# One edge tile in 112 fetched row by row by SyncE and ScalarE in a graph-network kernel

**Profiler page.** One profiled execution on the slowest core, in us unless ns is written; L12 is line 12 of the kernel. 1 busy time (PEld: TensorE's weight loads), 2 busy tenths in 40 slices (PEclk: granted clock), 3 DMA queues, 4 the chain that ended last, 5 costly groups with the idle time before them and its releaser, 6 DMA issues. The chain is left out here.

```text
span 24896.6 us, 149884 instructions
## 1 busy us (share of the span) xinstructions
PE 2039.5 (8%) x9830; PEld 1634.6 (7%) x9830; DVE 8993.4 (36%) x32533; ACT 929.9 (4%) x1379; POOL 18456.2 (74%) x18343
## 2 busy tenths in 40 slices
PE   2002000000100021111111200100010010001001
PEld 2001000000100021111111200000010010001001
DVE  5333222222222356666666422222233323332333
ACT  0000000000000011111111000000000000000000
POOL 4777777777777778888888677777767767776775
PEclk9999999999999965555555555555555555555555
DMA  1111222222222144444444311111111111111111
GB/s 48 53 52 54 78 79 78 71 78 79 64 66 65 58 109 103 105 103 104 103 104 103 102 53 52 51 51 53 53 48 52 53 46 52 53 52 46 53 52 42
DMA packets 1126900, 1691.88 MB, mean 68 GB/s; under 512 B 388249, under 2 KB 607267, under 8 KB 1126672
## 3 DMA queue, kind: packets, MB, share of 16 engines
q0 software_dynamic: 763520, 710.75, 15.2%
q1 hardware_dynamic: 363328, 980.63, 10.5%
HBM read 842.35 MB, written 850.64 MB: 68 GB/s over the span
## 5 line engine op out<-in xcount | busy, mean ns | idle before, releaser
L469 POOL DMA_INDIRECT rows<-table,idx x14112 | 13345.4, 946 | 4884.9 <-issue 4657.1
L1192 DVE SCALAR_TENSOR_TENSOR rows<-rows,mask_g 128x64 f32<-128x64 f32 x14112 | 4018.6, 285 | 9231.5 <-DMA rows<-table,idx 7700.2
L524 POOL DMA_INDIRECT by_src<-big,add_idx x1568 | 2513.0, 1603 | 493.6 <-issue 471.8
L504 POOL DMA_INDIRECT rows<-table_s,idx x1568 | 1512.1, 964 | 478.4 <-issue 452.6
L1188 DVE TENSOR_TENSOR rows<-rows,edge_w 128x448 f32<-128x448 f32 (+1 forms) x1344 | 527.2, 392 | 3147.8 <-DMA rows<-table,idx 3123.1
L667 PE MATMUL ps_last<-rows,chain 128*128 128x64 f32 x18 | 6.2, 446 | 15922.2 <-DVEq L1205 15922.2
L493 POOL DMA_INDIRECT agg<-partial,nidx x882 | 862.1, 977 | 288.8 <-issue 245.5
L780 PE MATMUL ps_main<-big,own 128*128 128x128 f32 x3136 | 726.7, 426 | 4252.4 <-ACT big L920 4252.4
L667 PEld LDWEIGHTS ps_last<-rows,chain 128*128 128x128 f32 x18 | 4.5, 313 | 15923.7 <-DVEq L1205 15923.7
L780 PEld LDWEIGHTS ps_main<-big,own 128*128 128x128 f32 x3136 | 678.9, 328 | 4300.2 <-issue 4300.2
L834 ACT COPY carry_rows<-ps_last 128x64 f32<-128x64 f32 x9 | 1.9, 212 | 17926.3 <-PE ps_last L667 17926.3
(11 more groups left out here) (186 smaller groups left out, 4629.2 us busy)
## 6 DMA issues: line engine op xcount, KB each, us to landing
partial<-rows SPq DMA_DIRECT2D x1008, 448.0 KB, 2.7
rows<-table,idx POOLq DMA_INDIRECT x14112, 2.4
fill_t<-zeros SPq DMA_DIRECT2D x224, 448.0 KB, 3.7
big<-sorted_src_row SPq DMA_DIRECT2D x196, 512.0 KB
big<-fill_t SPq DMA_DIRECT2D x196, 512.0 KB
partial<-own SPq DMA_DIRECT2D x196, 512.0 KB, 2.8
table<-own SPq DMA_DIRECT2D x126, 224.0 KB, 1.9
by_src<-zeros SPq DMA_DIRECT2D x56, 448.0 KB, 3.7
```

The source lines that it names most:

```text
L469: pool.indirect_dma_start(out=rows[:, s, u * F:(u + 1) * F], out_offset=None, in_=table, in_offset=bass.IndirectOffsetOnAxis(ap=idx[:, s, ...
L504: pool.indirect_dma_start(out=rows_s[:, h, u * H:(u + 1) * H], out_offset=None, in_=table_s, in_offset=bass.IndirectOffsetOnAxis(ap=idx1[: ...
L524: pool.indirect_dma_start(out=by_src[u % K1], out_offset=bass.IndirectOffsetOnAxis(ap=add_idx[:, h, u:u + 1], axis=0), in_=merged[:, h, u ...
L1192: step.up(nc.vector.scalar_tensor_tensor(rows[:, s, u * F:(u + 1) * F], before, mask_g[:, s, u:u + 1], rows[:, s, u * F:(u + 1) * F], ALU. ...
```

**Starting point.**

| | us |
|---|---|
| median of 3 runs | 24,924.99 |
| profiled execution, its own time | 24,898.43 |
| its span in the profile | 24,896.6 |
| GpSimd busy | 18,456.2 (74%) |
| VectorE busy | 8,993.4 (36%) |
| TensorE busy, matmul | 2,039.5 (8%) |
| ScalarE busy | 929.9 (4%) |

**Computes.**

```
edge_index = stack([src, dst])            # 200,000 edges over 12,500 nodes, sorted by dst
x = layernorm(x + four_gcn_convs(x))      # phases 0 to 3 of the kernel
x = layernorm(x + edge_mlp(x))            # one layer with messages of each edge, both ways
x = layernorm(x + two_gcn_convs(x))       # phases 4 and 5
x = layernorm(x + three_gin_layers(x))    # phases 6 to 8
# a convolution, with h of 64 columns per node:
msg = h[src] * norm                       # GIN: x[src] * edge_atten
agg = segment_sum(msg, dst, n)
```

**Patch.** Of each pair of loop turns (eight groups, 112 tiles) the last tile of the last group is no longer gathered by GpSimd. SyncE fetches 64 of its rows and ScalarE the other 64, each row with a register load of the source index and a DMA of 256 bytes whose address comes from that register, into a buffer `fetched` that has a slice for each pair. SyncE issues 11, 11, 11, 11, 11 and 9 rows ahead of the first six stores of the eight; ScalarE loops over its rows alone. VectorE waits for eight semaphores of 16 rows each before it takes that tile. The loops of GpSimd and VectorE have half as many turns, each twice as long.

```diff
+PAIRS = TURNS // 2
+FETCH_SEMS = 8
+PER_SEM = P // FETCH_SEMS
+SP_ROWS = [11, 11, 11, 11, 11, 9, 0, 0]
...
+        def fetch_row(eng, k, i, p):
+            if p % PER_SEM == 0:
+
+                eng.wait_ge(fetch_in[p // PER_SEM], (i + PAIRS * k) * (16 * PER_SEM) + 16)
+            column = (i * (2 * S) + (2 * S - 1)) * U + (U - 1)
+            row = eng.value_load(src_idx_pad[p:p + 1, bass.ds(column, 1)], min_val=0, max_val=NPAD - 1)
+            eng.dma_start(fetched[p:p + 1, bass.ds(i * F, F)], table[bass.ds(row, 1), :]).then_inc(fetch_in[p // PER_SEM], 16)
...
                 each = 2 * S
+                sp.wait_ge(table_out, 16 * NC * (k + 1))
+                sp.wait_ge(idx_ready, S)
                 with sp.Fori(0, G // each) as i:
                     for q in range(each):
                         n = i * each + q
                         s = q % S
+                        for p in range(sum(SP_ROWS[:q]), sum(SP_ROWS[:q + 1])):
+                            fetch_row(sp, k, i, p)
                         sp.wait_ge(summed, n + (G * k + S + 1))
...
-                with pool.Fori(0, TURNS) as i:
-                    for s in range(S):
-                        n = (i + TURNS * k) * S + s
+                with pool.Fori(0, PAIRS) as i:
+                    for q in range(2 * S):
...
-                        for u in range(U):
+                        for u in range(U - 1 if q == 2 * S - 1 else U):
                             pool.indirect_dma_start(
...
+            def fetch_rows(k):
+                act.wait_ge(table_out, 16 * NC * (k + 1))
+                act.wait_ge(idx_ready, S)
+                with act.Fori(0, PAIRS) as i:
+                    for p in range(P // 2, P):
+                        fetch_row(act, k, i, p)
...
             for k in range(PHASES):
+                fetch_rows(k)
                 take_carries(k)
...
+                                by_row = slot == 2 * S - 1 and q == len(PARTS) - 1
+                                if by_row:
+                                    for part in range(FETCH_SEMS):
+                                        v.wait_ge(fetch_in[part], (i + PAIRS * k) * (16 * PER_SEM) + (16 * PER_SEM + 16))
...
+                            taken = fetched[:, bass.ds(i * F, F)] if by_row else rows[:, s, u * F:(u + 1) * F]
                             step.up(nc.vector.scalar_tensor_tensor(
                                 rows[:, s, u * F:(u + 1) * F], before, mask_g[:, s, u:u + 1],
-                                rows[:, s, u * F:(u + 1) * F], ALU.mult, ALU.add))
+                                taken, ALU.mult, ALU.add))
```

More of the change, by code:

```diff
@@ L51 @@
 assert U % 2 == 0
-assert sum(PARTS) == U
+assert sum(PARTS) == U and PARTS[-1] == 1 and TURNS % 2 == 0 and sum(SP_ROWS) == P // 2 and len(SP_ROWS) == 2 * S
 assert BN_PARTS * BN_LEN == N and BN_LEN <= 512
@@ L135, in gnn_program @@
         rows = sb("rows", [P, S, U * F])
+        fetched = sb("fetched", [P, PAIRS * F])
         idx = sb("idx", [P, S, U], U32)
@@ L243, in gnn_program @@
         rows_in = [[sem("rows_in%d_%d" % (s, q)) for q in range(len(PARTS))] for s in range(S)]
+        fetch_in = [sem("fetch_in%d" % q) for q in range(FETCH_SEMS)]
         summed = sem("summed")
@@ L348, in _ @@
                 sp.sem_inc(stored[s], 16)
+            for part in fetch_in:
+                sp.sem_inc(part, 16)
             def store_table(k):
@@ L460, in gather_edges @@
                 pool.wait_ge(table_out, 16 * NC * (k + 1))
-                with pool.Fori(0, TURNS) as i:
-                    for s in range(S):
-                        n = (i + TURNS * k) * S + s
+                with pool.Fori(0, PAIRS) as i:
+                    for q in range(2 * S):
+                        s, turn = q % S, i * 2 + (q // S + TURNS * k)
+                        n = i * (2 * S) + (q + TURNS * S * k)
                         pool.wait_ge(idx_ready, n + 1)
-                        pool.wait_ge(stored[s], (i + TURNS * k) * 16 + 16)
+                        pool.wait_ge(stored[s], turn * 16 + 16)
                         pool.wait_ge(summed, n + 2)
                         pool.sem_inc(pool_go, 1)
-                        for u in range(U):
+                        for u in range(U - 1 if q == 2 * S - 1 else U):
                             pool.indirect_dma_start(
@@ L1171, in add_runs @@
                 settle()
[L1172 to L1175, removed]
+                with v.Fori(0, PAIRS) as i:
+                    step.enter(i, 2 * S * (U + 1 + weighted * len(PARTS)))
+                    for slot in range(2 * S):
+                        s, turn = slot % S, i * 2 + (slot // S + TURNS * k)
+                        here = i * (2 * S) + slot
+                        n = here + TURNS * S * k
                         if k == 0:
@@ L1182, in add_runs @@
                                 n_in = PARTS[q]
-                                v.wait_ge(rows_in[s][q], (i + TURNS * k) * (16 * n_in) + 16 * n_in)
+                                by_row = slot == 2 * S - 1 and q == len(PARTS) - 1
+                                if by_row:
+                                    for part in range(FETCH_SEMS):
+                                        v.wait_ge(fetch_in[part], (i + PAIRS * k) * (16 * PER_SEM) + (16 * PER_SEM + 16))
+                                elif s == S - 1 and q == len(PARTS) - 1:
+                                    v.wait_ge(rows_in[s][q], (i + PAIRS * k) * 16 + 16)
+                                else:
+                                    v.wait_ge(rows_in[s][q], turn * (16 * n_in) + 16 * n_in)
                                 v.sem_inc(v_go, 1)
                                 if weighted:
-                                    fresh = rows[:, s, u * F:(u + n_in) * F].rearrange("p (u f) -> p u f", f=F)
-                                    weight = edge_w[:, bass.ds((i * S + s) * U + u, n_in)].unsqueeze(2).to_broadcast([P, n_in, F])
+                                    fresh = fetched[:, bass.ds(i * F, F)] if by_row else rows[:, s, u * F:(u + n_in) * F]
+                                    fresh = fresh.rearrange("p (u f) -> p u f", f=F)
+                                    weight = edge_w[:, bass.ds(here * U + u, n_in)].unsqueeze(2).to_broadcast([P, n_in, F])
                                     step.up(tt(fresh, fresh, weight, ALU.mult))
@@ L1205, in add_runs @@
                         v.sem_inc(summed, 1)
-                        ahead = bass.ds((i * S + (s + S)) * U, U)
+                        ahead = bass.ds((i * (2 * S) + (slot + S)) * U, U)
                         nc.vector.tensor_copy(idx[:, s], src_idx_pad[:, ahead]).then_inc(idx_ready, 1)
                         step.up(nc.vector.tensor_copy(mask_g[:, s], mask_pad[:, ahead]))
-                    step.leave(TURNS)
+                    step.leave(PAIRS)
                 settle()
```

**After the run.**

| | before | after |
|---|---|---|
| median, us | 24,922.94 (4 runs) | 24,777.24 (4 runs, 24,767.49 to 24,780.27) |
| profiled execution, its span, us | 24,896.6 | 24,765.7 |
| instructions in the profile | 149,884 | 263,225 |

A forecast was written before the change was run, and what follows sets the result against it. GpSimd's issue of gathers was taken as the pace. From 24,922.94 us, 159 us for 126 gathers came off, less about 10 us for more DMAs in flight, the rows fitting beside: 24,775 us expected, range 24,745 to 24,900 us.

The forecast's parts named there:

- the removed term: In the nine gather phases, 126 gathers taken off GpSimd at 1.26 us each save 159 us.
- The rows fit: On SyncE and ScalarE, 64 rows at 1.5 to 1.7 us take 96 to 109 us, within about 140 us.
- the bound of about 1 us that came from the flag: Flag write to next instruction, 0.96 us on ScalarE, 1.06 us to SyncE's next DMA, including semaphore wait, register load, branch.
- The other side of the forecast: Rows at 2.4 us plus stores need 158 us on SyncE, which becomes the pace: about 27,200 us; slower, chance 0.20.
- about 10 us off for more DMAs in flight: About 10 us taken off the saving because the fetched rows put more DMAs in flight.
- all 126 gathers on the path: In the gather phases, every removed gather counts in full, 159 us, since GpSimd waits for nobody.

**Why the prediction was right, and where a step of it missed.**

**The main cause.** The kernel became faster, 24,777.24 us after 24,922.94 us, because 126 indirect gathers were taken off GpSimd, which sets the pace of the nine gather phases. Gathers follow each other every 1.25 us (1,201 of them in 1,500 us of phase 6), so 126 are worth 157 us. With these gathers left out and nothing fetched in their place the kernel took 24,766.01 us where the kernel before, timed anew beside it, took 24,916.73 us, a ratio of 0.9941 (interval 0.9927 to 0.9954); that of the change is 0.9941 (0.9928 to 0.9954). With the new loops and all gathers kept it took 24,913.32 us, ratio 0.9998 (0.9989 to 1.0007), so the loops have no part in it that can be measured.

**What bounds the kernel, and the removed term.** The prediction read it from idle time of GpSimd that nothing but issue ended and priced a gather at 1.26 us from the distance of neighbouring stores, 159 us in all. That held: 157 us by the pace in the trace. Between the two traces the gathers and the idle time before them fell by 143.5 us only, since the mean gather was 947 ns after and 946 ns before, some 18 us over all of them. The profiled execution of the kernel before was 25 us faster than the median of its other runs (24,898.43 us, 24,922.94 us), which fits this; that it is the cause is not shown.

**The rows fit.** The prediction put a row at 1.5 to 1.7 us, from the time in which two engines went on after a flag was written and loaded, and from the distance of two DMAs. It was 1.43 to 1.47 us on SyncE and 1.50 us on ScalarE, at and just under the low end, or 91 to 96 us for 64 rows in the 140 us of eight groups. A row's register load took 276 ns at the median on SyncE and 289 ns on ScalarE, far under the bound of about 1 us that came from the flag, where a semaphore wait and a branch stood beside the load. The Trainium skill, page "DMA: Bandwidth & Descriptors", section "Latency and other measured facts", has about 600 ns as the floor of a register load; here the smallest was 262 ns, so the measurement decides against that figure for a load of one index from SBUF. The other side of the forecast, SyncE as the pace, is real and was avoided by the split alone: with all 128 rows on SyncE the kernel took 32,098.83 us, and GpSimd waited 6,769 us for stores that came late. With 64 rows no idle time ahead of a gather of GpSimd is put down to a store in the trace.

**The step that missed: about 10 us off for more DMAs in flight.** The prediction gave no row for this term, and there is no such cost that can be measured. With all rows fetched in vain and all gathers kept the kernel took 24,907.63 us, ratio 0.9996 to before (interval 0.9987 to 1.0005), the slowest of eleven runs took less than the median before, and a gather took 946 ns as before. After the result I read 1 ns more per gather in the trace as contention of the rows and expected 24,930 to 24,945 us for that run; that reading fell as well, since kernels without any row show 947 and 949 ns.

**The term that the prediction lacked: the end of a phase.** The prediction put all 126 gathers on the path, since GpSimd waits for nobody. At the end of a phase it does wait: its wait for the last store rose from 52.5 to 67.2 us over the nine phases. Its last gather ends earlier, but VectorE still has to take the last two gathered tiles and then the fetched one, so at each phase end the gather taken off saves next to nothing. Of these 14.7 us, some 10.9 are there with nothing fetched too, 1.2 us a phase or nearly one gather, and the other 3.8 fit the 0.33 to 0.68 us more that VectorE spent ahead of the fetched tile, where it waits for eight semaphores, 3.7 us over the nine phase ends. The sum from the traces is thus 157 - 15 = 142 us, with 146 us measured between the medians. That the forecast of 24,775 us came within 3 us of the time is partly luck: it had an unfounded term of 10 us in the place of this one of 15 us. The saving by the interval of the ratio, 115 to 179 us, would not have told them apart; the separate runs and the waits did.

**What to carry to other kernels.**

Where one engine's issue of transfers is the pace, as with GpSimd's gathers here, each transfer moved off it is worth its whole distance to the next, and idle engines can take it over even in a far dearer way: 128 DMAs in the place of one cost nothing here that could be measured. Price the replacement by time per engine and stretch, not by bytes, and split it until each queue has time left: 64 rows of 1.5 us on an engine fit into 140 us, 128 on one engine did not and cost 7,300 us. What is moved off saves nothing where the engine then waits for the rest of the chain, as at the end of each phase.

**What the runs showed of the hardware.**

A row of 256 bytes is not one packet. ScalarE's queue has 258,048 packets and 2.58 MB for 8,064 DMAs, 32 packets and 320 bytes each. In the trace half of these packets have 16 bytes and half have 4, so a row is 16 pieces of 16 bytes and 16 packets of 4 bytes. The Trainium skill, page "DMA: Bandwidth & Descriptors", section "Why a DMA increments its semaphore by 16 and not by 1", says that a DMA is spread over up to 16 engines and that each of them ends with a write to the semaphore; the trace agrees: 16 packets with data and 16 of 4 bytes fit 16 engines.

The instruction stream has a size of its own: SyncE's and ScalarE's unrolled rows and the longer loops raised the fetched instructions from 44 packets (0.36 MB) to 2,117 (17.34 MB), at 0.2% of the DMA engines' time; with the longer loops alone it was 702 packets (5.75 MB). At a turn of its loop SyncE's next row started 4.9 us after the store before. 3.4 us of this lie between the branch and the next instruction in the trace; no run here shows what they are spent on.
